# Moving a batch's last value burst into the next step, with later keys' remainder and later division on VectorE, in an attention and expert kernel

## The chip, the cores and the metric

One core of one Trainium2 chip. The metric is the device time of one execution in microseconds, median of the runs shown. The profile is of one further execution.

## The reference

Cross attention, then a layer with eight experts, for 32 batches of 112 rows and 256 columns, context 375 rows, 16 heads of 16:

```
q = split_heads(layernorm(x) @ Wq.T + bq); k, v = split_heads(ctx @ Wk.T + bk), split_heads(ctx @ Wv.T + bv)
scores = einsum(q, k) * scale;  scores = where(mask == 0, -1e10, scores);  probs = softmax(scores)
x = x + (probs @ v) @ Wo.T + bo
x = x + ffn(layernorm(x))      # router, two of eight experts a row, gelu, residual, layernorm
```

Only the attention stage is touched by the change.

## The kernel before, in words

`attention_block` runs a software pipeline over the batches. Step i projects batch i+1 (its turned rows xT, queries Q, keys K0 and K1), finds the largest score of each row for the 16 heads of batch i and projects its values (V01, V2), attends for batch i-1 (scores, exponentials, values), and works on the output of batch i-2 (counted in the code as output, one step behind): OT turns the summed values, VectorE divides by the sums, AT turns again, WO projects. A further batch behind, the second norm (X2) and the router (LG) follow. `split_steps` (line 63) writes the first five and last steps out and loops over the rest by two. Every engine runs its own list of instructions in the order written, and semaphores join the lists, so the order within a step is by hand.

A step has slots n = 0 to 13 on TensorE (lines 839 to 864). This is the order of TensorE in each slot: `attend_scores(n)` (S0 to S11 below: one mask matmul, two score matmuls), `find_max(2n)` for n < 8 (f0, f2, ... below), the value burst `attend_values` when there is one (V0 to V3 below: 12 matmuls of a group of four heads, at n = 4, 7, 10 and 13), `find_max(2n+1)`, and then the jobs of `JOB_AT` (line 197) in the order of `JOBS` (line 190). f has three banks (`NA`), so f(h) waits for VectorE to have taken the maximum of h-3 (line 736). The scores have two (`NS`), so S(n) waits for exponential n-2. All jobs share two PSUM banks `pj`, dealt out in turn by `JOBS` (line 191); `bank_free` (line 704) makes a job wait until what the job two before it in that list left has been read.

VectorE's step (lines 561 to 665): stats_now, then for each n the two maxima 2n and 2n+1 (line 577), xtl at n = 0, the reciprocal of the sums and the product `at` at n = 1 (lines 583, 585), the low half kl of the keys at n = 3 and 4 (line 590), small operations of the norm at n = 5 and 8, and at n = 9 to 11 the weights' remainders, X plus WO (635), its statistics (639) and xt2_lo (643), which empties the bank that f0 of the next step uses.

ScalarE's step (lines 411 to 492): exponential n for each n (421), xth at n = 0, four qf at n = 2 (444), kh0 and kh1 at n = 3 and 4 (453), att at n = 5 (459), two weight conversions at n = 6, values at n = 7 and 8, neg_top at n = 9 with a DMA (483) into the row of `stack` that S0 of the next step waits for (line 755), xt2_hi at n = 11 and, at n = 12, the copy ots of the summed values (488) and the split of the next context (406). V0 of a step waits for ots of the batch before (line 770).

SyncE's queue (lines 272 to 322) writes q, kh and kl to DRAM (296, 298, 302, 307) and, once all have landed, reads them back as `stack` (314), half of it ahead of the wait for S11. f0 of the next step waits for that first half, f8 for the other.

Of the kernel before, what the change touches and what calls it, by code (L numbers as in the profile page):

```python
# [32 lines left out]
B, S, T, D = 32, 112, 375, 256  # L33
# [49 lines left out]
def attention_block(nc, sems, ctx, t, keep_all, rows, w2_halves):  # L83
# [103 lines left out]
    ot = ps("ot", [P, 512], F32)  # L187
    pj = [ps(f"pj{k}", [P, 512], F32) for k in range(2)]

    JOBS = ["xT", "OT", "Q", "K0", "K1", "AT", "V01", "V2", "MT", "WO"]  # L190
    bank = {job: pj[n % 2] for n, job in enumerate(JOBS)}


    turned2 = sa[0][:, 0:HALVES * S]
    logits_out = sa[1][0:S, 0:E]
    WO_AT, X2_AT, LG_AT = 10, 11, 9
    JOB_AT = {"xT": 0, "OT": 0, "Q": 2, "K0": 3, "K1": 4, "AT": 5, "V01": 6, "V2": 7, "MT": 9, "WO": WO_AT}


    loaded = {n: sem("ld_" + n) for n in ("x0", "x", "w", "small", "mask_k", "wo", "fixed")}  # L200
# [198 lines left out]
    @block.scalar  # L399
    def _(act):  # L400
        def split_context(b, u):

            act.wait_ge(ct_in[u], (b // 2 + 1) * 16 if isinstance(b, int) else (b - u) * 8 + 16)
            if not isinstance(b, int) or b >= 2:
                act.wait_ge(done["V2"], b - 1)
            nc.scalar.copy(cth[:, u, :, :].rearrange("p a t -> p (a t)"), ct[:, u, :]).then_inc(ct_hi, 1)  # L406

        split_context(0, 0)
        act.wait_ge(ready, 1)

        def step(i, u, project, find, attend, output, norm, split_next, load_next):
            w = 1 - u
            for n in range(SLOTS + 1):
                if attend and n < SLOTS:

                    act.wait_ge(b_scored[n], i)
                    if n >= RING:
                        act.wait_ge(b_pv[(n - RING) // CH], i)
                    elif not isinstance(i, int) or i >= 2:
                        act.wait_ge(b_pv[(n + SLOTS - RING) // CH], i - 1)  # L420
                    nc.scalar.activation(pt[0:KC, n % RING, :], sbk[n % NS][0:KC, 0:HG * S], ACT.Exp,  # L421
                                         scale=SCORE_SCALE).then_inc(b_exp[n], 1)
                if n == 11 and norm:
                    act.wait_ge(done["X2"], i - 2)
                    reached(act, done["LG"], i - 3)
                    nc.scalar.copy(xt2[:, 0:HALVES].rearrange("p q s -> p (q s)"), turned2).then_inc(xt2_hi, 1)
                if n == 6 and find:

                    act.wait_ge(w_loaded, 16 * i + 16)
                    nc.scalar.mul(w1h[:, i, :], w_in[:, 0, :], WE)  # L430
                    reached(act, w_stored, 16 * i)
                    nc.scalar.mul(w2_out[:, 0, :], w_in[:, 1, :], WE).then_inc(w_hi, 1)
                if n == 0 and project:
                    act.wait_ge(done["xT"], i + 2)
                    reached(act, done["Q"], i + 1)
                    nc.scalar.copy(xth[:].rearrange("p a s -> p (a s)"),
                                   bank["xT"][:, 0:HALVES * S]).then_inc(xt_hi, 1)
                if n == 2 and project:

                    act.wait_ge(done["Q"], i + 2)  # L440
                    reached(act, q_hi, i + 1)
                    for half in range(HALVES):
                        for r in range(2):
                            last = nc.scalar.activation(qf[:, half, r, :], bank["Q"][:, half * S:(half + 1) * S],
                                                        ACT.Identity, scale=parity[:, r:r + 1],
                                                        bias=bq_par[:, half, r:r + 1])
                    last.then_inc(q_biased, 1)
                if n in (3, 4) and project:
                    half = n - 3
                    act.wait_ge(done[f"K{half}"], i + 2)  # L450
                    if not isinstance(i, int) or i >= 1:
                        act.wait_ge(spilled[w], in_spill(i - 1, w))
                    nc.scalar.activation(kh[:, w, half, :], bank[f"K{half}"][:, 0:T], ACT.Identity,
                                         bias=bqk16[:, 1, half:half + 1]).then_inc(k_hi[half], 1)
                if n == 5 and output:
                    act.wait_ge(done["AT"], i - 1)
                    if not isinstance(i, int) or i >= 3:
                        act.wait_ge(done["WO"], i - 2)
                    nc.scalar.copy(att[:].rearrange("p a s -> p (a s)"),
                                   bank["AT"][:, 0:HALVES * S]).then_inc(att_out, 1)  # L460
                if n == 7 and find:
                    act.wait_ge(done["V01"], i + 1)
                    if not isinstance(i, int) or i >= 2:
                        act.wait_ge(b_pv[GROUPS - 1], i - 1)
                    nc.scalar.activation(vt[:, u, 0:2, :, 0:DH],
                                         bank["V01"][0:KC, :].rearrange("p (c h d) -> p c h d", c=2, h=H),
                                         ACT.Copy, scale=1.0 / WS).then_inc(v_out[0], 1)
                if n == 8 and find:
                    act.wait_ge(done["V2"], i + 1)
                    nc.scalar.activation(vt[:, u, 2, :, 0:DH],  # L470
                                         bank["V2"][0:KC, 0:D].rearrange("p (h d) -> p h d", h=H),
                                         ACT.Copy, scale=1.0 / WS).then_inc(v_out[1], 1)
                if n == 9 and find:

                    act.wait_ge(done["MT"], i + 1)
                    reached(act, top_in, i * 16)
                    nc.scalar.mul(neg_top[:], bank["MT"][0:PAIRS, 0:2 * S], -1.0 / TOP_UNIT).then_inc(top_out, 1)
                    act.wait_ge(top_out, i + 1)
                    if not isinstance(i, int) or i >= 2:
                        act.wait_ge(b_scored[SLOTS - 1], i - 1)  # L480
                    if isinstance(i, int) and i == 0:
                        act.wait_ge(unit_set, 1)
                    act.dma_start(stack[96:97, u, :, T:ROW], neg_top[:]).then_inc(top_in, 16)
                if n == SLOTS and attend:

                    act.wait_ge(b_pv[GROUPS - 1], i)
                    reached(act, done["OT"], i - 1)
                    nc.scalar.copy(ots[:], ot[:, 0:GROUPS * S]).then_inc(ot_out, 1)
                if n == SLOTS and isinstance(i, int) and i == -1:
                    split_context(1, 1)  # L490
                if n == SLOTS and split_next and (not isinstance(i, int) or i >= 0):
                    split_context(i + 2, u)

        split_steps(act, step)

    @block.vector
    def _(dve):
# [63 lines left out]
        def step(i, u, project, find, attend, output, norm, split_next, load_next):  # L561
# [9 lines left out]
            for n in range(SLOTS):  # L571
                if n < 8 and find:
                    for h in (2 * n, 2 * n + 1):
# [2 lines left out]
                        dve.wait_ge(a_scored[h], i + 1)  # L576
                        V.tensor_tensor_reduce(sa[h % NA][0:S, 0:T], sa[h % NA][0:S, 0:T], mask_add[:], 1.0, -3.0e38,  # L577
                                               ALU.add, ALU.max, top[:, u, h:h + 1]).then_inc(a_top[h], 1)
                if n == 1 and output:

                    dve.wait_ge(done["OT"], i - 1)
                    o = bank["OT"][0:S, :].rearrange("p (h d) -> p h d", h=H)
# [1 line left out]
                    dve.wait_ge(rs_out, i - 1)  # L584
                    V.tensor_tensor(at[:], o[:, :, 0:DH], rsum[:].to_broadcast([S, H, DH]),
                                    ALU.mult).then_inc(at_out, 1)
                if n in (3, 4) and project:
                    half = n - 3
                    dve.wait_ge(k_hi[half], i + 2)
                    V.scalar_tensor_tensor(kl[:, w, half, :], bank[f"K{half}"][:, 0:T], bqk16[:, 1, half:half + 1],  # L590
                                           kh[:, w, half, :], ALU.add, ALU.subtract).then_inc(k_lo[half], 1)
# [81 lines left out]
    def _(pe):  # L673
# [26 lines left out]
        def step(i, u, project, find, attend, output, norm, split_next, load_next):  # L700
# [3 lines left out]
            def bank_free(job):  # L704
# [14 lines left out]
                if n % 2 == 0:  # L719
                    reached(pe, top_out, i if later else min(i, B))  # L720
                    if not later and i == 0:
                        pe.wait_ge(k_hi[1], 1)
                        pe.wait_ge(k_lo[1], 1)
                else:
                    reached(pe, x2_out, i - 2 if later else min(i - 2, B))
                    reached(pe, v_out[1], i if later else min(i, B))
                    if not later and i == 0:
                        pe.wait_ge(k_hi[0], 1)
                        pe.wait_ge(k_lo[0], 1)

            def find_max(h):

# [28 lines left out]
                              stack[:, w, 2 * g + q, T:ROW], start=False, stop=(q == 1))  # L761
                last.then_inc(b_scored[n], 1)

            def attend_values(g):

                for c in range(CH):
                    pe.wait_ge(b_exp[CH * g + c], i)
                if g == 0:
                    pe.wait_ge(v_out[1], i)
                    reached(pe, ot_out, i - 1)  # L770
                for c in range(CH):
                    for j in range(HG):
                        last = MM(ot[32 * j:32 * j + DV, g * S:(g + 1) * S], vt[:, w, c, HG * g + j, :],  # L773
                                  pt[0:KC, (CH * g + c) % RING, j * S:(j + 1) * S], start=(c == 0), stop=(c == CH - 1),
                                  tile_position=(0, 32 * j))
                last.then_inc(b_pv[g], 1)
# [62 lines left out]
            for n in range(SLOTS + 2):  # L839
                if attend and n < SLOTS:  # L840
                    attend_scores(n)
                if find and n < 8:
                    find_max(2 * n)
                if attend and n >= CH + 1 and n % CH == 1:
                    attend_values(n // CH - 1)
                if find and n < 8:
                    find_max(2 * n + 1)
                for name in JOBS:
# [804 lines left out]
```

## Time and profile before

| | us |
|---|---|
| median of 3 runs | 1222.19 (1217.23 to 1223.35) |
| the profiled execution | 1218.46 |
| its span, first to last instruction | 1216.4 |

The attention stage takes the first 680 us of it. How to read the rows further down: a line of the timeline has the start of an instruction in us from the span's start, its duration, engine, line, operation and tiles, and how many like it were merged; in brackets the idle time of the engine ahead of it and what ended that. Ends of matmuls are modelled, so distances from start to start tell more than durations do.

### The profile page before, as it was taken

The numbers are of one execution on the slowest core, as the hardware profiler recorded it, in microseconds if no ns is written. First come the engines' busy times: TensorE is split into PE (matmuls) and PEld (weight loads), VectorE is DVE, ScalarE is ACT, GpSimd is POOL, SyncE is SP. The second block draws the span as 40 slices with busy tenths as digits, with TensorE's granted clock in tenths as the row PEclk, the third lists the DMA queues.
The fourth block names the chain that finished last, engine by engine and source line by source line (L and its number), as shares of the span: only waits on it lengthen the run. The fifth ranks groups of instructions, "written<-read, shape, count | busy, mean of one in ns | idle before, by whom it ended". The sixth has DMA issues, their size and how long they took to land. (4 is left out here: it accounts for less than half of the span.)

```text
span 1216.4 us, 32469 instructions
## 1 busy us (share of the span) xinstructions
PE 1021.8 (84%) x10470; PEld 799.2 (66%) x10471; DVE 842.3 (69%) x2500; ACT 549.3 (45%) x1241; POOL 432.1 (36%) x428
## 2 busy tenths in 40 slices
PE   2599999999999999999999315999999999999362
PEld 1366666666666666666666214988888888898241
DVE  5677777777787777777776694666666666665268
ACT  1266666666666666666665102333333333333143
POOL 4332323323232323323230043344444444442255
PEclk9699999999999999999999657999999999999686
DMA  9655655655555555556542422111111111120595
GB/s 216 157 155 148 174 146 165 167 157 164 158 169 146 172 151 170 164 150 168 160 143 81 175 110 85 41 47 52 49 46 43 52 49 46 43 53 27 132 225 151
DMA packets 131273, 149.17 MB, mean 123 GB/s; under 512 B 37324, under 2 KB 117016, under 8 KB 130072
## 3 DMA queue, kind: packets, MB, share of 16 engines
q1 hardware_dynamic: 123992, 130.06, 39.0%
q0 software_dynamic: 6720, 18.36, 4.9%
q8 instruction: 28, 0.46, 0.2%
q10 hardware_dynamic: 512, 0.12, 0.1%
q14 instruction: 21, 0.17, 0.0%
HBM read 94.03 MB, written 54.35 MB: 122 GB/s over the span
## 5 line engine op out<-in xcount | busy, mean ns | idle before, releaser
L577 DVE CUSTOM_DVE_ANT_0 sa<-sa,mask_add 112x375 f32<-112x375 f32 x512 | 270.8, 569 | 42.9 <-PE sa L744 41.4
L421 ACT ACTIVATE pt<-sb 125x448 f32<-125x448 f32 x384 | 208.8, 545 | 126.5 <-PE sb L760 99.7
L1283 ACT ACTIVATE g<-hb,b 128x256 f32<-128x256 f32 x280 | 117.3, 470 | 268.6 <-PE hb L1247 268.6
L744 PE MATMUL sa<-stack 96*112 96x375 f16 x512 | 159.1, 343 | 45.9 <-DVE top L577 22.4
L1245 PE MATMUL hb<-xt,w1h 128*128 128x256 f16 x560 | 153.5, 274 | 1.7 <-DVE xt L1306 1.7
L1246 PE MATMUL hb<-xt,w1h 128*128 128x256 f16 x560 | 153.4, 274 | 0.0
L1247 PE MATMUL hb<-xt,w1l 128*128 128x256 f16 x560 | 153.4, 274 | 0.0
L1313 DVE CAST hh<-g 128x512 f16<-128x512 f32 x140 | 68.1, 487 | 122.3 <-ACT g L1283 122.3
L1260 PE MATMUL yb<-w2l,hh 128*128 x560 | 152.6, 273 | 0.0
L1261 PE MATMUL yb<-w2h,hl 128*128 x560 | 152.6, 273 | 0.0
L1259 PE MATMUL yb<-w2h,hh 128*128 x560 | 152.6, 273 | 0.0
L1181 POOL DMA_INDIRECT y<-ys,put_now x70 | 74.4, 1063 | 197.6 <-DVE ys L1327 187.0
L352 POOL TENSOR_TENSOR ctl<-ct,cth 128x750 f16<-128x750 f32 x32 | 51.7, 1617 | 259.3 <-ACT cth L406 259.3
L756 PE MATMUL sb<-mask_t,sel 125*128 125x448 bf16 x384 | 136.5, 355 | 2.4 <-DVE bo_all L658 1.0
L760 PE MATMUL sb<-stack 97*128 97x224 f16 x768 | 137.4, 260 | 0.0
L744 PEld LDWEIGHTS sa<-stack 96*112 96x112 f16 x512 | 63.6, 130 | 88.5 <-DVE top L577 53.9
L773 PE MATMUL ot<-pt,vt 125*17 125x112 f32 x3072 | 98.5, 261 | 17.7 <-ACT pt L421 17.7
L760 PEld LDWEIGHTS sb<-stack 97*128 97x128 f16 x768 | 76.0, 99 | 46.9 <-issue 0.6
L1315 DVE TENSOR_TENSOR hl<-g,hh 128x512 f16<-128x512 f32 x140 | 101.8, 727 | 4.8
L773 PEld LDWEIGHTS ot<-pt,vt 125*17 125x17 f32 x3072 | 67.0, 97 | 43.2 <-issue 43.2
L1172 POOL DMA_INDIRECT xr<-rows,take_now x70 | 70.0, 1001 | 45.9 <-issue 20.3
L577 DVE DVE_READ_ACCUMULATOR2_ANT top<- 112x1 f32 x512 | 72.2, 141 | 0.0
(224 smaller groups left out, 2173.3 us busy)
## 6 DMA issues: line engine op xcount, KB each, us to landing
stack<-spill SPq DMA_DIRECT2D x192, 149.8 KB, 3.1
w_in<-in_w SPq DMA_DIRECT2D x32, 512.0 KB, 4.6
ct<-in_ctxT SPq DMA_DIRECT2D x32, 375.0 KB, 3.3
spill<-kh SPq DMA_DIRECT2D x64, 187.5 KB, 3.3
w_halves<-w_out SPq DMA_DIRECT2D x32, 256.0 KB, 3.3
spill<-qh SPq DMA_DIRECT2D x64, 112.0 KB, 2.5
y<-y SPq DMA_DIRECT2D x16, 448.0 KB, 13.3
spill<-kl SPq DMA_DIRECT2D x32, 187.5 KB, 3.5
```

The source lines that it names most:

```text
L421: nc.scalar.activation(pt[0:KC, n % RING, :], sbk[n % NS][0:KC, 0:HG * S], ACT.Exp, scale=SCORE_SCALE).then_inc(b_exp[n], 1)
L577: V.tensor_tensor_reduce(sa[h % NA][0:S, 0:T], sa[h % NA][0:S, 0:T], mask_add[:], 1.0, -3.0e38, ALU.add, ALU.max, top[:, u, h:h + 1]).then ...
L744: MM(sa[h % NA][0:S, 0:T], stack[0:96, u, h // 2, T + q:T + q + S], stack[0:96, u, h // 2, 0:T], start=True, stop=True).then_inc(a_scored[ ...
L756: MM(sbk[n % NS][:, 0:HG * S].rearrange("p (h s) -> p h s", h=HG), sel[:], mask_t[:, c, :].unsqueeze(1).to_broadcast([KC, HG, S]), start=T ...
L760: last = MM(sbk[n % NS][:, 2 * S * q:2 * S * (q + 1)], stack[:, w, 2 * g + q, KC * c:KC * c + P], stack[:, w, 2 * g + q, T:ROW], start=Fal ...
L773: last = MM(ot[32 * j:32 * j + DV, g * S:(g + 1) * S], vt[:, w, c, HG * g + j, :], pt[0:KC, (CH * g + c) % RING, j * S:(j + 1) * S], start ...
L1245: MM(out, w1h[:, e1, a, cols], xt[:, u, a, :], start=(a == 0), stop=False)
L1246: MM(out, w1h[:, e1, a, cols], xt[:, u, HALVES + a, :], start=False, stop=False)
L1247: last = MM(out, w1l[:, e1, a, cols], xt[:, u, a, :], start=False, stop=(a == HALVES - 1))
L1259: MM(out, hh[:, w, f, tok], w2h[:, e2, f, :], start=(f == 0), stop=False)
L1260: MM(out, hh[:, w, f, tok], w2l[:, e2, f, :], start=False, stop=False)
L1261: last = MM(out, hl[:, w, f, tok], w2h[:, e2, f, :], start=False, stop=(f == FC - 1))
```

## The change

The value burst of the last group of heads leaves slot 13 of a batch's own step and is issued in slot 1 of the next one. With it ScalarE's copy ots goes from n = 12 to n = 3 of the next step, the job OT from slot 0 to slot 4, the reciprocal and the product from n = 1 to n = 5, AT from slot 5 to slot 6 and att from n = 5 to n = 7. VectorE's two kl go from n = 3 and 4 to n = 4 and 5. `JOBS` has a new order, which deals the two banks out anew: OT now takes K0's bank after it, AT that of K1.

```diff
-    JOBS = ["xT", "OT", "Q", "K0", "K1", "AT", "V01", "V2", "MT", "WO"]
+    JOBS = ["xT", "Q", "K0", "K1", "OT", "AT", "V01", "V2", "MT", "WO"]
...
-    JOB_AT = {"xT": 0, "OT": 0, "Q": 2, "K0": 3, "K1": 4, "AT": 5, "V01": 6, "V2": 7, "MT": 9, "WO": WO_AT}
+    JOB_AT = {"xT": 0, "Q": 2, "K0": 3, "K1": 4, "OT": 4, "AT": 6, "V01": 6, "V2": 7, "MT": 9, "WO": WO_AT}
...   ScalarE
+                if n == 3 and output:
+                    act.wait_ge(b_pv[GROUPS - 1], i - 1)
+                    reached(act, done["OT"], i - 2)
+                    nc.scalar.copy(ots[:], ot[:, 0:GROUPS * S]).then_inc(ot_out, 1)
...
-                if n == 5 and output:
+                if n == 7 and output:
                     act.wait_ge(done["AT"], i - 1)
...
-                if n == SLOTS and attend:
-                    act.wait_ge(b_pv[GROUPS - 1], i)
-                    reached(act, done["OT"], i - 1)
-                    nc.scalar.copy(ots[:], ot[:, 0:GROUPS * S]).then_inc(ot_out, 1)
...   VectorE
-                if n == 1 and output:
+                if n == 5 and output:
                     dve.wait_ge(done["OT"], i - 1)
...
-                if n in (3, 4) and project:
-                    half = n - 3
+                if n in (4, 5) and project:
+                    half = n - 4
                     dve.wait_ge(k_hi[half], i + 2)
...   TensorE
-            def attend_values(g):
+            def attend_values(g, made, v):
                 for c in range(CH):
-                    pe.wait_ge(b_exp[CH * g + c], i)
+                    pe.wait_ge(b_exp[CH * g + c], made)
...
-                if attend and n >= CH + 1 and n % CH == 1:
-                    attend_values(n // CH - 1)
+                if attend and n > CH and n < SLOTS and n % CH == 1:
+                    attend_values(n // CH - 1, i, w)
+                if output and n == 1:
+                    attend_values(GROUPS - 1, i - 1, u)
```

## Rows read from the trace of the kernel before

**Rows 1.** The page: span of the profiled execution

```profile
span 1216.4 us, 32469 instructions
```

**Rows 2.** Windows: stretch:length, busy of PE, PEld, DVE, ACT, POOL, granted clock, DMA

```profile
300.00:600.00 300.00, 279.26 (x3272) 202.54 (x3270) 229.97 (x801) 192.26 (x431) 96.20 (x95) 1.00 0.58 162
...
660.00:680.00 20.00, 15.52 (x204) 10.24 (x202) 8.79 (x34) 9.01 (x20) 2.50 (x5) 0.96 0.08 26
```

**Rows 3.** Waits, 300 to 600 us: who for whom, us in total, times, longest

```profile
PEld sa L744 <- DVE top L577: 25.9, 46, 0.7
...
PE ot L773 <- ACT pt L421: 8.0, 15, 0.5
...
PEld sb L756 <- DMA stack<-neg_top: 0.7, 4, 0.2
```

**Rows 4.** Timeline of TensorE over one step, 411 to 431 us

```profile
411.60 0.48 PE L744 MATMUL sa<-stack 96*112 96x375 f16 x2
...
414.55 0.21 PE L694 MATMUL pj<-xth,wh 128*128 128x112 f16 x1
...
415.14 0.35 PE L756 MATMUL sb<-mask_t,sel 125*128 125x448 bf16 x1
...
417.74 0.77 PE L773 MATMUL ot<-pt,vt 125*17 125x112 f32 x24
418.44 0.37 PE L744 MATMUL sa<-stack 96*112 96x375 f16 x1
...
419.61 0.35 PE L756 MATMUL sb<-mask_t,sel 125*128 125x448 bf16 x1
...
420.32 0.36 PE L811 MATMUL pj<-ident,at 112*128 112x112 f32 x2
...
421.81 0.27 PE L694 MATMUL pj<-wh,cth 128*125 128x256 f16 x1
...
429.09 0.36 PE L862 MATMUL sa<-ident,xn 112*128 112x112 f32 x2
429.98 0.77 PE L773 MATMUL ot<-pt,vt 125*17 125x112 f32 x24 [0.53 <-ACT pt L421]
430.68 0.36 PE L756 MATMUL sb<-mask_t,sel 125*128 125x448 bf16 x1
...
431.07 0.48 PE L744 MATMUL sa<-stack 96*112 96x375 f16 x2
```

**Rows 5.** Timeline of VectorE, the same step

```profile
414.65 0.25 DVE L583 RECIPROCAL rsum<-pj 112x16 f32<-112x16 f32 x1
...
415.28 0.55 DVE L577 CUSTOM_DVE_ANT_0 sa<-sa,mask_add 112x375 f32<-112x375 f32 x1
...
415.75 0.59 DVE L577 CUSTOM_DVE_ANT_0 sa<-sa,mask_add 112x375 f32<-112x375 f32 x1
...
418.00 0.61 DVE L590 SCALAR_TENSOR_TENSOR kl<-pj,bqk,kh 128x375 f16<-128x375 f32 x1 [0.59 <-ACT kh L453]
...
430.10 0.39 DVE L643 TENSOR_TENSOR xt<-sa,xt 128x224 f16<-128x224 f32 x1
```

**Rows 6.** Timeline of ScalarE, the same step

```profile
411.33 0.53 ACT L488 COPY ots<-ot 128x448 f32<-128x448 f32 x1 [0.73 <-PE ot L773]
...
415.34 1.45 ACT L444 ACTIVATE qf<-pj,bq_par,parity 128x112 f32<-128x112 f32 x4 [0.90 <-PE pj L696]
...
427.39 0.66 ACTq L483 DMA_DIRECT2D stack<-neg_top  x1
...
429.29 0.54 ACT L421 ACTIVATE pt<-sb 125x448 f32<-125x448 f32 x1 [0.60 <-PE sb L760]
```

**Rows 7.** SyncE's queue: issues in the same step

```profile
422.57 0.57 SPq L307 DMA_DIRECT2D spill<-kl  x1
...
426.51 0.91 SPq L314 DMA_DIRECT2D stack<-spill  x2
```

**Rows 8.** DMA issues by form: KB each, median us from issue to landing

```profile
stack<-spill SPq DMA_DIRECT2D x192, 149.8 KB, 3.1
```

More of the change, by code:

```diff
@@ L721, in bank_free @@
                     if not later and i == 0:
-                        pe.wait_ge(k_hi[1], 1)
-                        pe.wait_ge(k_lo[1], 1)
+                        pe.wait_ge(k_hi[0], 1)
+                        pe.wait_ge(k_lo[0], 1)
                 else:
@@ L727, in bank_free @@
                     if not later and i == 0:
-                        pe.wait_ge(k_hi[0], 1)
-                        pe.wait_ge(k_lo[0], 1)
+                        pe.wait_ge(k_hi[1], 1)
+                        pe.wait_ge(k_lo[1], 1)
             def find_max(h):
@@ L772, in attend_values @@
                     for j in range(HG):
-                        last = MM(ot[32 * j:32 * j + DV, g * S:(g + 1) * S], vt[:, w, c, HG * g + j, :],
+                        last = MM(ot[32 * j:32 * j + DV, g * S:(g + 1) * S], vt[:, v, c, HG * g + j, :],
                                   pt[0:KC, (CH * g + c) % RING, j * S:(j + 1) * S], start=(c == 0), stop=(c == CH - 1),
```

## The prediction

> **What bounds the kernel now.** I read the windows first. From 300 to 600 us TensorE counts 279 us busy, VectorE 230, ScalarE 192, at a granted clock of 1.00 [rows 2]. Ends of matmuls are modelled, so I trust starts. From f0 to the next f0 the step takes 431.07 - 411.60 = 19.47 us [rows 4]; 300 us hold 15 such steps, and the wait ahead of V3 is there 15 times [rows 3]. Next the waits. Two of TensorE's stand out: on VectorE's maxima ahead of an f (25.9 us over the 15 steps on the weight loads alone), and on ScalarE ahead of V3, 8.0 us [rows 3]. From start to start the latter is 0.69 us a step: the two transposes of X2 start at 429.09 and need 0.20, V3 starts at 429.98 [rows 4]. So TensorE's list sets the pace, lengthened by what its instructions wait for, and no engine is full. What decides on the change is which wait each instruction of that list meets in its new place.
>
> All times from here on are us since f0 of a step, that is minus 411.60 before. These stand in the rows: Q 2.95, S3 3.54, V0 6.14, f9 6.84, S5 8.01, AT 8.72, V01 10.21, V3 18.38, next S0 19.08, next f0 19.47 [rows 4].
>
> **Prices.** S costs 0.39 (430.68 to 431.07), an f 0.16 (0.48 for two less the 0.32 of one), a value burst 0.70 (417.74 to 418.44), 0.09 more where an f leads into it, Q 0.60 (414.55 to 415.14), f9 with K1 1.17 (418.44 to 419.61), so K1 0.97 and 0.20 for an f ahead of it [rows 4]; AT and xT are two transposes of 0.10, OT four in 0.43 (an estimate from the same transposes). A maximum occupies VectorE for 0.47 to 0.50, reciprocal and product 0.63 (414.65 to 415.28), kl 0.61 [rows 5]. A maximum starts some 0.5 after its f and releases the f three later 0.05 after its end (an estimate from the pattern of the rows). On ScalarE qf starts 0.80 after Q and takes 1.45, ots 0.53, an exponential 0.59 after its S, 0.54 long [rows 6].
>
> **What the change removes.** V3 and its wait go from the end of the step: 0.70 + 0.69. No instruction is added or dropped.
>
> **Walk through the new step.** f0 at 0, f1 0.16, xT 0.32, S1 0.52, f2 0.91, V3 1.16 to 1.86 (its exponentials are long done), f3 1.86, S2 2.07, f4 2.46. f5 needs maximum 2. That one follows xtl and ends near 2.6, so f5 is at 2.62 and Q at 2.83. V3 is thus absorbed by time that TensorE waited anyway, and Q even starts 0.1 earlier. S3 3.43, f6 3.82, f7 3.98 (without the division ahead of it VectorE is early, the wait there is gone), K0 4.14 to 5.10, S4 5.10, f8 5.49.
>
> V0 waits for ots, now behind qf and exponential 3 in ScalarE's list: qf 3.63, exponential 4.96, ots 5.40 to 5.93. V0 starts at 6.08 in place of 5.74: 0.34 lost. kh0, behind ots, comes at 5.83 and is no matter. f9 6.78, K1 6.98 to 7.95.
>
> OT needs K0's bank, so kl0, which now stands behind maxima 8 and 9. Maximum 9 starts 0.53 after f9, at 7.31, kl0 at 7.78 to 8.39. OT starts at 8.46: **0.51 lost**. It ends at 8.89; S5 8.89 (8.01 before), f10 9.28, f11 9.44, S6 9.60, f12 9.99, f13 10.45 after maximum 10.
>
> AT needs the product and K1's bank, so kl1. VectorE has maximum 10 at 9.78, 11 at 10.26, reciprocal and product 10.76 to 11.4, kl1 11.38 to 11.99. AT starts at 12.05 where TensorE was ready at 10.66: **1.39 lost**. Queued behind it are V01, S7, f14 and all the rest, and VectorE and ScalarE run dry in turn. V01 starts at 12.25, before 10.21: from here on everything is 2.04 later. att at n = 7 lands just as V2 wants the bank, no loss.
>
> The Trainium skill's page Perfetto Trace Analysis, Optimizing Tensor Performance, says that matmul groups rotating through different banks let the emptying of one overlap the matmuls of the next. By that rule OT would cost nothing, since K1's matmuls lie between it and K0, and the sum would be some 15 us smaller. The walk goes against it, as kl0 stands behind a maximum that itself waits for f9; no trace yet shows which holds.
>
> **The end of the step.** Without V3, S0 could follow X2: 17.69 + 2.04 = 19.73. But f0 needs xt2_lo, whose end was 430.49, so 18.89 + 2.04 = 20.93 [rows 5]; hence f0 not before 20.97. And S0 needs the DMA of neg_top, issued at 15.79 + 2.04 = 17.83 [rows 6]. Its landing is not shown. It was waited for 4 times of 15 at S0, 3.3 after its issue [rows 3, 4], so 3.3 is the upper end (f0 at 21.51, all of V3's gain lost); below 2.75 it doesn't count, as xt2_lo is later. Between, I take 2.9: S0 20.72, f0 21.11. The new step is **21.1, 1.64 longer**. V3 leaving the end gains only about 0.4 of its 1.39, its cover being the chain exponential 11, xt2_hi, xt2_lo.
>
> **Other queues.** SyncE's kl issue was at 10.97 with kl0 and kl1 long done; kl1 now ends at 11.99, so it is issued at 12.1, 1.1 later. The last read of the first half of `stack` was issued at 15.4 and landed at about 15.4 + 3.1 = 18.5 [rows 7, 8]; it moves to 19.6, still ahead of f0 at 21.1. Its cover is the longer step itself: were the step below 19.7, f0 would wait for this. GpSimd and the query writes move by -0.1.
>
> **Sum.** Steps 2 to 30 have both projection and output: 29 x 1.64 = 47.6. Step 31 has no kl1, about 1.0. The other edge steps keep their chains, 0. 1218.46 (span 1216.4 [rows 1] and 2.1 around it) + 48.6 = **1267**. The median of the runs is 3.7 above the profiled execution, within what the range takes in. Bounds of the landing: 1263 to 1279.
>
> **Rivals.** *Faster: the waits are covered.* If VectorE got through kl0, division and kl1 before TensorE asks, only the removals count: 0.69 at V3 and a part of the 1.7 a step (25.9 / 15) that weight loads wait for maxima [rows 3]. The floor is the DMA chain, unchanged in length: last landing 18.5, so at best 0.9 a step, 29 x 0.9 = 26: 1192. For it: VectorE idles 0.59 ahead of kl0 [rows 5] and has 70 us of 300 free. Against: the idle comes from waiting for TensorE's own results, and AT stands only one S and two f behind f11. It decides if the wait at AT stays under 0.3. Chance 0.06.
>
> *No difference.* The wait at AT shrinks to that of the product ending on time, and gain and loss meet within 6 us: 1222. Chance 0.04.
>
> *Half.* One of the two new waits is as computed and the other covered, for instance OT free as the rule has it and AT's wait near 0.6: 0.8 a step, 1243. Chance 0.09.
>
> *The clock.* The granted clock was 1.00 in the steady stage and 0.96 in the stretch where TensorE counted 15.5 of 20 us busy [rows 2]; the new step counts about 18.2 of 21.1, 17.2 of 20. At 0.96 TensorE's 17.5 of work a step would stretch by 0.7: 1288. The skill's page TensorE: Matmul & The Clock Gate, Part 1, says that an idle engine's clock is halved and sustained work frees it; by it several short waits in a step leave the clock at the level of 2.4 GHz. Chance 0.04.
>
> *The change doesn't do what it says*: excluded, the new order stands in the lists of all three engines.
>
> **How the numbers follow.** The forecast, 1267 with its own range 1254 to 1280 (each of some eight handoffs may be off by 0.05, and the landing), has 0.77. From 1243 to 1281 it and the half case lie, over 8 in 10; the faster, the equal and the clock case are left out. A measurement of this kernel tells about 0.5% from no change, 6 us: faster 0.07, same 0.05, slower 0.88.
>
> **What would show it.** In the new profile: f0 to f0 near 21.1; a wait of about 1.4 ahead of AT (L811 before) ended by VectorE's kl, one of about 0.5 ahead of OT ended by kl, none at V3 in slot 1, V0 waiting for ots; VectorE idle over 1 us ahead of maximum 10; f0 released by xt2_lo or the DMA of neg_top; clock 1.00. A step under 20.3, or AT going without a wait, would make it wrong.

## The result, and the profile after

The changed kernel takes 1319.21 us (1310.34 to 1322.76, 4 runs) against 1221.79 for the kernel before on the same chip: ratio 1.081, 95% interval 1.077 to 1.085. Slower was forecast, but by 45 us and not by 97, and 1319 lies outside the range. The profiled execution took 1310.34, its span 1308.4, 92.0 above that of [rows 1]. From f0 of step 2 to f0 of step 31 it takes 656.4 us in place of 565.5, so 90.9 of the 92.0 are in the 29 steps that the sum was made over.

One step of TensorE in the changed kernel, the counterpart of [rows 4]:

```profile
419.29 0.53 PE L744 MATMUL sa<-stack 96*112 96x375 f16 x2 [0.71 <-DVE xt L643]
...
420.51 0.77 PE L773 MATMUL ot<-pt,vt 125*17 125x112 f32 x24
421.82 0.37 PE L744 MATMUL sa<-stack 96*112 96x375 f16 x1 [0.54 <-DVE top L577]
...
423.29 0.21 PE L694 MATMUL pj<-xth,wh 128*128 128x112 f16 x1
...
425.94 0.32 PE L744 MATMUL sa<-stack 96*112 96x375 f16 x1
426.54 0.77 PE L773 MATMUL ot<-pt,vt 125*17 125x112 f32 x24 [0.28 <-ACT ots L452]
427.24 0.37 PE L744 MATMUL sa<-stack 96*112 96x375 f16 x1
...
428.98 0.62 PE L790 MATMUL pj<-ident,ots 128*112 128x128 f32 x4 [0.41 <-DVE kl L590]
...
432.65 0.38 PE L811 MATMUL pj<-ident,at 112*128 112x112 f32 x2 [1.32 <-DVE kl L590]
...
440.34 0.35 PE L756 MATMUL sb<-mask_t,sel 125*128 125x448 bf16 x1
...
441.70 0.50 PE L744 MATMUL sa<-stack 96*112 96x375 f16 x2 [0.81 <-DVE xt L643]
```

The step is 441.70 - 419.29 = 22.41 us (22.2 and 22.4 in turn). V3 (420.51) waits for nothing. The waits at V0 (426.54), OT (428.98) and AT (432.65) are where the prediction put them, with the releasers it named. But f3 (421.82), behind V3, waits 0.54 for a maximum, and Q (423.29) starts 4.00 after f0 where the walk had 2.83. So about 1.15 us are lost before Q. VectorE in the same step (counterpart of [rows 5]):

```profile
418.84 0.39 DVE L643 TENSOR_TENSOR xt<-sa,xt 128x224 f16<-128x224 f32 x1
419.87 1.38 DVE L570 COPY stats_now<-stats 112x6 f32<-112x6 f32 x1 [0.63 <-PE sa L744]
421.16 0.54 DVE L577 CUSTOM_DVE_ANT_0 sa<-sa,mask_add 112x375 f32<-112x375 f32 x1
...
430.29 0.56 DVE L577 CUSTOM_DVE_ANT_0 sa<-sa,mask_add 112x375 f32<-112x375 f32 x1 [1.46 <-PE sa L744]
...
431.27 0.25 DVE L583 RECIPROCAL rsum<-pj 112x16 f32<-112x16 f32 x1
...
431.90 0.60 DVE L590 SCALAR_TENSOR_TENSOR kl<-pj,bqk,kh 128x375 f16<-128x375 f32 x1
```

A copy of six numbers a row, stats_now, takes 1.38 us. The first maximum stands behind it. Over all steps, in the changed kernel (durations in ns: least, median, greatest):

```profile
L570 DVE COPY stats_now<-stats x32: 161/1404/1491, 104.1 to 771.9; 112x6 f32<-112x6 f32 x32
```

In the kernel before the same 32 copies took 160 to 176 ns. What runs beside it is ctl, GpSimd's part of the split of the next context (the low half, made from ScalarE's high half cth), in the changed kernel's timeline of GpSimd:

```profile
419.61 1.61 POOL L352 TENSOR_TENSOR ctl<-ct,cth 128x750 f16<-128x750 f32 x1 [7.83 <-ACT cth L406]
```

It ends at 421.22; the copy ends at 421.25. So it is in each of the 28 steps that have a ctl: the copy ends 0.02 to 0.03 behind it. In the four edge steps without ctl the copy is short. Before, ctl began about 1.06 after f0 and the copy was over at 0.65. ctl follows ScalarE's cast cth, and cth used to stand behind ots, which waited for V3. The change took ots away from there, so cth and ctl come earlier; and it holds f0, for which the copy waits, back until xt2_lo. The two now meet.

Who waits for whom, changed kernel, 300 to 600 us (counterpart of [rows 3]; total, times, longest; 13 steps):

```profile
PE pj L811 <- DVE kl L590: 17.1, 13, 1.3
...
PE sa L744 <- DVE xt L643: 9.9, 13, 0.8
...
PE pj L790 <- DVE kl L590: 5.3, 13, 0.4
...
PE ot L773 <- ACT ots L452: 3.6, 13, 0.3
```

There is a second thing: not all steps are 22.3. Of the 29, five take 23.9 to 24.1. In windows of the changed kernel (columns as in [rows 2]):

```profile
273.40:276.80 3.40, 3.40 (x18) 2.93 (x15) 0.95 (x4) 0.00 (x0) 1.18 (x2) 0.50 0.25 72
...
300.00:600.00 300.00, 251.49 (x2843) 176.54 (x2842) 215.21 (x690) 166.75 (x373) 79.57 (x78) 0.99 0.49 137
```

The granted clock is at its lower level (0.50, 1.2 GHz) for a stretch of 3.4 us, five times in the regular steps, and always over V01: each of the five begins 0.2 to 0.4 us behind the start of AT, the end of its wait. Every one of the 29 steps has that wait, and only in five does the stretch follow it; what picks them is not shown.

### The profile page after: what moved, and what is told of

Its sections match the earlier page's. It is cut to its first block and busy times, and to the rows that moved or that the text cites. A ratio compares the mean times of both kernels' runs of the same rounds, so it can differ in the third digit from the quotient of the medians.

```text
span 1308.4 us, 32440 instructions
## 1 busy us (share of the span) xinstructions
PE 1049.8 (80%) x10470; PEld 806.2 (62%) x10471; DVE 878.8 (67%) x2500; ACT 551.6 (42%) x1241; POOL 433.6 (33%) x428
## 5 line engine op out<-in xcount | busy, mean ns | idle before, releaser
L367 POOL TENSOR_TENSOR qm<-qf,keep 128x448 f32<-128x448 f32 x32 | 36.3, 1134 | 150.6 <-ACT qf L444 150.6
```

## The experiments

They ran on three chips. The kernel before took 1232.34 us on the first (the copy ahead of ctl, the collision, kl later and kl as before), 1229.21 on the second (ctl waits, the division, the rearrangement) and 1222.39 on the third (the rest). An unedited run of it on the second is there to say why:

> The kernel before without any edit, for a trace on the chip of these runs. Both theories: step 19.5 us, or up to 0.3 longer where transfers land later on this chip; copy stats_now 0.17.

Measured: 1231.99, step 19.7 and less regular than 19.47, as S0 and now and then f0 wait for their DMAs. The copy takes 0.17 in the median, as expected, but five of the 32 take 0.63 to 1.56. In these five ctl starts 0.4 us behind f0 or earlier, four times where f0 had waited for its DMA; in all other steps ctl starts 0.58 or more behind f0 and the copy is short. So the two meet in the kernel before as well, when f0 is late. So I compare steps (median of 20, f0 to f0) and quote ratios beside them. The changed kernel's step is 22.3.

**The copy ahead of ctl.** In the changed kernel each step's copy moves ahead of the wait for f0; a bn_stats of two columns takes its place and carries the waits.

```diff
+            if norm:
+                dve.wait_ge(st_out, i - 2)
+                reached(dve, n_made, i - 3)
+                V.tensor_copy(stats_now[:], stats2[:]).then_inc(st_taken, 1)
             if find:
...
                 dve.wait_ge(a_scored[0], i + 1)
             if norm:
-                dve.wait_ge(st_out, i - 2)
-                reached(dve, n_made, i - 3)
-                V.tensor_copy(stats_now[:], stats2[:]).then_inc(st_taken, 1)
+                V.bn_stats(spare[:], bo_all[:, 0:2])
```

> The changed kernel with the copy stats_now issued ahead of the wait for f0 in place of behind it (a small bn_stats takes its old place and carries the waits). Theory: the copy takes 1.40 us only because GpSimd's split of the context (ctl) is running when it starts and the two shut each other out; issued at about -0.1 us, before ctl starts at 0.27, it takes 0.17. Then the first maximum starts near 0.7 in place of 1.82, the step is 1.1 shorter (22.3 to 21.2) and the profiled execution falls by about 33 us, by up to 40 if the dips of the granted clock go with it: 1270 to 1280. Rival (the copy is slow of itself, from waiting for the statistics' write): it still takes 1.4 us wherever it stands, and the time moves by less than 5 us. Rival (the copy is covered by TensorE's list): it gets short and the time stays at 1310.

Measured: step 21.2, profiled 1274.8, ratio 1.035 (1.029 to 1.041). The copy in this run, and one step of it, ScalarE's cth, VectorE's copy, GpSimd's ctl and VectorE's bn_stats:

```profile
L567 DVE COPY stats_now<-stats x32: 159/160/1499, 106.3 to 737.7; 112x6 f32<-112x6 f32 x32
```

```profile
233.56 0.83 ACT L407 CAST cth<-ct 128x750 f16<-128x750 f32 x1
...
234.28 0.17 DVE L567 COPY stats_now<-stats 112x6 f32<-112x6 f32 x1 [0.19 <-issue]
...
234.47 1.61 POOL L353 TENSOR_TENSOR ctl<-ct,cth 128x750 f16<-128x750 f32 x1 [7.82 <-ACT cth L407]
234.61 0.16 DVE L573 BATCH_NORM_STATS2 spare<-bo_all 112x6 f32<-112x2 f32 x1 [0.15 <-PE sa L747]
```

Now the copy is first and short. That ctl starts 0.02 behind its end is no sign that the copy held ctl: ctl starts 0.08 behind the end of cth (234.39), and 0.08 is the median of that distance in every run, except where the wait for the copy is added. So the runs show ctl holding the copy and not the reverse. The bn_stats, 0.16 long, runs in the midst of ctl and isn't held, here and in all 27 steps where it does so: being small and on VectorE isn't enough to be shut out. Both rivals fall: the copy is not slow of itself, and it was on the path.

**ctl waits for the copy.** Nothing moved or taken away, one wait added on GpSimd ahead of ctl.

```diff
             pool.wait_ge(ct_hi, b + 1)
+            if taken is not None:
+                pool.wait_ge(st_taken, taken)
...
-                    split_context(i + 2, u)
+                    split_context(i + 2, u, i - 1 if not isinstance(i, int) or i >= 2 else None)
```

> The changed kernel with one wait added on GpSimd: ctl starts only when VectorE has made the copy stats_now. Nothing is moved and nothing is taken away. Theory (the two shut each other out): the copy falls from 1.40 to about 0.17 us, the first maximum starts near 0.7, the step falls from 22.3 to 21.2, and the ratio to the kernel before from 1.081 to about 1.045, where the kernel with the copy moved ahead had 1.035. ctl starts at 0.8 in place of 0.27 and K0 still finds it done. Rival (something else delays the copy, such as VectorE's own write of the statistics): the copy stays at 1.40, and an added wait can only cost.

Measured: step 21.1 and 21.4 in turn, ratio 1.041 (1.037 to 1.045), as expected. The copies of this run:

```profile
L572 DVE COPY stats_now<-stats x32: 160/172/173, 104.5 to 738.5; 112x6 f32<-112x6 f32 x32
```

An added wait makes the kernel 1.0 us a step faster. This is the plainest proof that ctl held the copy.

**The collision put into the kernel before.** cth goes ahead of ots at the end of ScalarE's step.

```diff
-                if n == SLOTS and attend:
...
-                    nc.scalar.copy(ots[:], ot[:, 0:GROUPS * S]).then_inc(ot_out, 1)
...
                     split_context(i + 2, u)
+                if n == SLOTS and attend:
...
+                    nc.scalar.copy(ots[:], ot[:, 0:GROUPS * S]).then_inc(ot_out, 1)
```

> The kernel before with one exchange on ScalarE at the end of a step: the cast of the next context (cth) ahead of the copy ots. ctl then starts about 1.2 us earlier, at -0.2 in place of 1.06, and is running when the copy stats_now comes at 0.48. Theory: the copy waits for ctl's end at about 1.4 and takes some 0.9 us instead of 0.17, the step grows by 0.6 to 0.9, 29 steps by 17 to 26 us: 1236 to 1244 profiled. Rival (not ctl): the copy keeps 0.17 and the time stays within 3 us of 1218.

Measured: ratio 1.003 (1.001 to 1.006), 5 us between the medians, a quarter of what was expected. The copy took 0.44 us in the median, as ctl started earlier than I had reckoned (0.63 before f0 and not 0.2) and was often nearly over. Where they met in full, VectorE's line and GpSimd's:

```profile
447.65 1.01 DVE L570 COPY stats_now<-stats 112x6 f32<-112x6 f32 x1 [1.00 <-PE sa L744]
```

```profile
447.02 1.61 POOL L352 TENSOR_TENSOR ctl<-ct,cth 128x750 f16<-128x750 f32 x1 [7.26 <-ACT cth L406]
```

448.66 against 448.63: again the copy ends with ctl. The mechanism holds, my size for it did not. How much of the 5 us is the copies' is not shown: ots comes later too, f0 waits for the read back of the stack in 8 of some 15 steps (4.7 us), and there is no trace of the kernel before on that chip.

**Only kl later, in the kernel before.**

```diff
-                if n in (3, 4) and project:
-                    half = n - 3
+                if n in (4, 5) and project:
+                    half = n - 4
```

> The kernel before with only the two kl moved from n = 3 and 4 to n = 4 and 5 on VectorE. Here AT's bank is that of K0 and V01's that of K1, so V01 waits for the second kl, which ends near 10.5 in place of 9.4; V01 stood at 10.2. Theory: 0.2 to 0.4 us a step, 6 to 12 us in all: 1225 to 1231, a small part of the 92 us. Rival (the late kl is the main cost, through the write and read back of the stack): 1 us a step or more, 1248 or above.

Measured: ratio 1.004 (1.001 to 1.007), 6.1 us between the medians and 1 to 8 us by the interval, the low end of the expected 6 to 12. V01 waits 10.4 us in 15 steps for kl. The later kl alone is cheap; its cost in the changed kernel is made by the bank that OT and AT share with the keys.

**kl as before, in the changed kernel.** The same two lines the other way round.

> The changed kernel with the two kl put back to n = 3 and 4. OT then finds its bank free (saves 0.5) and AT waits for the product alone (saves 0.5 to 0.6). Theory: 1.0 to 1.1 us a step less, 29 to 32 us: about 1280, with stats_now still at 1.4. Rival (AT's wait is the product's, not the key's): less than 0.5 a step, 1295 or above.

Measured: step 21.2, 1.15 less, profiled 1264.7, ratio 1.028 (1.023 to 1.034). The step is about as expected; the time is 15 us below the expected 1280, some 8 of it from the clock. The wait at OT is gone, that at AT is 0.7 and ends with the product (TensorE, 300 to 600 us):

```profile
PE pj L811 <- DVE at L585: 9.9, 14, 0.7
PE sb L756 <- DMA stack<-neg_top: 9.3, 14, 1.3
```

The second line is new: S0 waits for the DMA of neg_top, 0.7 a step. The copy is still long. There is no dip of the clock in the regular steps.

**Division and second kl ahead of maxima 10 and 11.**

```diff
             for n in range(SLOTS):
-                if n < 8 and find:
-                    for h in (2 * n, 2 * n + 1):
...
                 if n == 5 and output:
...
+                if n == 5 and project:
+                    half = 1
...
+                if n < 8 and find:
+                    for h in (2 * n, 2 * n + 1):
...
+                if n == 4 and project:
+                    half = 0
```

> The changed kernel with reciprocal, product and second kl issued ahead of maxima 10 and 11 in place of behind them. VectorE idles 1.46 us there now. Theory: the product and kl are done near 10.3 on the walk's scale, TensorE waits a little at f13 for maximum 10 (0.5 more) and not at all at AT (1.39 less), so 0.8 to 0.9 us a step less: 22.3 to 21.4, ratio about 1.055. Rival (the wait at AT is only shifted to the maxima, as VectorE has the same work to do): within 0.3 us a step of the changed kernel.

Measured: step 21.3, 1.0 less, ratio 1.034 (1.030 to 1.038), more than the 0.8 to 0.9 and 1.055 expected, as the dips went too. No wait is left at AT, TensorE waits some 0.6 a step more for maxima (20.7 us in 14 steps in place of 11.1 in 13), and again there is no dip of the clock in the regular steps, though the copy is as long as ever.

**Both cures together**, kl as before and the copy first.

> The changed kernel with both edits that each gave about 1.15 us a step: the two kl back at n = 3 and 4, the copy ahead of ctl. Theory (separate terms on one path): together 2.3, step 22.3 to 20.0, ratio 1.015 to 1.025. Rival (the DMA of neg_top, already waited for with the kl alone, takes a part back): step 20.2 to 20.6, ratio 1.025 to 1.04.

Measured: step 20.0, ratio 1.013 (1.010 to 1.015). 22.3 less 1.15 and 1.15: the terms add, and the neg_top DMA takes only some 0.2 a step. The ratio is a little under the range of the theory.

**The changed kernel again**, on another chip.

> The changed kernel without any edit, for its granted clock on another chip. Theory (the dips of the clock come with the 1.3 us wait at AT together with the long copy): 4 to 10 dips of 3.4 us within the stage, each worth 1.7, steps of 22.3 otherwise, 1305 to 1325. Rival (they belonged to that chip): none or one, 1300 to 1310.

Measured: 1315.8, regular steps 22.2 and 22.4 to the hundredth, and nine of the 29 at 23.8 to 24.1, with the clock at 0.50 for 3.4 us in each (one more dip comes early, in step 2):

```profile
482.30:485.70 3.40, 3.40 (x20) 2.65 (x22) 0.80 (x4) 0.28 (x1) 1.03 (x2) 0.50 0.32 87
```

AT starts at 481.88 there, behind its wait of 1.31. So the dips belong to the kernel and not to one chip. In the regular part they came five and nine times in its two traces, three times and once where only the copy was cured, so the long copy isn't needed for them, and not at all in the three changed kernels whose wait at AT is 0.7 or less. It needn't be AT: the rearranged kernel below, with no wait there, has three, each behind a wait of 1.45 to 2.1 at S0 or f0. The kernel before has one on the second chip and one with the collision put in, both behind a wait of 1.2 at f0. In all these traces, from 95 us to the end of the stage, each such dip began within 1.8 us of the end of a TensorE wait of 1.2 to 2.1. That a long wait brings them is the reading that fits; it wasn't tried by itself, and most such waits bring none.

**A rearrangement that keeps the burst in slot 1.** ots at n = 1, OT just ahead of K1, division at n = 4, kl, AT and att as before, the copy first.

```diff
-    JOBS = ["xT", "Q", "K0", "K1", "OT", "AT", "V01", "V2", "MT", "WO"]
-    JOB_AT = {... "K1": 4, "OT": 4, "AT": 6, ...}
+    JOBS = ["xT", "Q", "K0", "OT", "K1", "AT", "V01", "V2", "MT", "WO"]
+    JOB_AT = {... "K1": 4, "OT": 4, "AT": 5, ...}
...
```

> The value burst of the last group stays in slot 1 of the next step, as in the changed kernel, but ots is copied at n = 1, OT stands between V0's slot and K1, the division comes at n = 4 ahead of the second kl, kl at n = 3 and 4, AT at slot 5 and att at n = 5 as before, and the copy stats_now is made ahead of ctl. Theory (all of the loss is in the four waits of the walk and the copy): no new wait is left on TensorE; the step is bound by the DMA of neg_top and by xt2_lo at 19.0 to 19.1 us in place of 19.47, 0.4 us a step, 12 us in all, ratio 0.988 to 0.993. Rival (moving the burst costs by itself, because TensorE has no idle time in slot 1): the step is 19.5 to 20.1, ratio 1.00 to 1.03.

Measured: ratio 1.002 (0.999 to 1.004), step 19.7: neither faster nor slower, where 0.988 to 0.993 was expected. That lies in the rival's range, but its reason, a cost of the burst in slot 1, isn't what the trace has: V3 waits for nothing, AT starts 8.68 after f0, as before the change, and nothing waits at OT or AT. But at the end of the step (300 to 600 us):

```profile
PEld sb L759 <- DMA stack<-neg_top: 21.3, 15, 2.3
```

S0 waits 1.2 to 1.4 us a step for the DMA of neg_top. What the burst gave has turned into that wait. The DMA is issued 15.75 after f0 and S0 starts 3.4 later, so the upper bound of the prediction, 3.3 to its landing, was the right one here. In the changed kernel S0 doesn't wait for it: the DMA is issued at 438.45 and S0 starts at 440.34, so it landed within 1.89. ScalarE's line there:

```profile
438.45 0.66 ACTq L488 DMA_DIRECT2D stack<-neg_top  x1
```

What differs is how close it stands behind SyncE's reads of `stack`, 150 KB each. From the issue of the last of them to its own issue are 2.6 us in the changed kernel, 1.15 with both cures, 0.66 with kl as before and 0.25 here; from its issue to its landing 1.8, 2.1, 2.7 and 3.3 (medians of 20 steps). That the reads hold it up fits these; it wasn't tried by itself.

**The same with neg_top earlier**, MT in slot 8 and neg_top at n = 8.

```diff
-    JOB_AT = {... "MT": 9, ...}
+    JOB_AT = {... "MT": 8, ...}
...
-                if n == 9 and find:
+                if n == 8 and find:
```

> The rearranged kernel with MT in slot 8 and neg_top at n = 8, so that its DMA is issued about 0.4 us earlier. In the rearranged kernel S0 waits 1.3 us a step for that DMA and nothing else of the four new waits is left. Theory (the DMA of neg_top is what took the place of V3): the step shortens by 0.3 to 0.4, ratio 0.983 to 0.995. Rival (the read back of the stack holds f0 as well, landing near 19.4): less than 0.15 us a step, ratio 0.997 to 1.004.

Measured: 1213.88 us against 1222.39, ratio 0.993 (0.991 to 0.995), step 19.0; S0's wait falls:

```profile
PEld sb L759 <- DMA stack<-neg_top: 13.2, 14, 1.2
```

This one beats both kernels, the one before by 0.7%. Its control, the same two lines in the kernel before:

> The kernel before with MT in slot 8 and neg_top at n = 8 alone. S0 there stands behind V3 and waits for the DMA in some steps only, 0.2 us at most. Theory: within 0.3%, ratio 0.996 to 1.001. Rival (a chip on which that DMA lands late gains already without the burst moved): 0.990 to 0.996.

Measured: ratio 1.000 (0.998 to 1.002). The two lines alone gain nothing; the gain needs them together with the rearrangement. That moved the burst, OT, the division and the copy at once, and which of these it needs was not tried.

## Why the prediction was wrong

- *V3 absorbed in slot 1*: right, no wait there. That the wait for f5 would vanish and Q start at 2.83: wrong in this kernel (4.00), right once the copy was cured.
- *V0 waits 0.34 for ots*: right. f8 at 425.94 to V0 at 426.54 is 0.60, less 0.25.
- *OT waits 0.51*: right. From f9 at 427.24, with 1.17 for it and K1, to OT at 428.98 are 0.57 of waiting, and the trace has the wait in each of its 13 steps: kl0 stood behind a maximum, as the walk had it. With kl in its old place the same two banks cost OT nothing. By the Trainium skill's page Perfetto Trace Analysis, Optimizing Tensor Performance, groups that rotate through banks overlap with the emptying; with kl in its old place the trace agrees; in the changed kernel it doesn't, as the emptying comes too late.
- *AT waits 1.39*: right, 1.32 by the trace's own count.
- *f0 held by xt2_lo or by neg_top, 21.11*: right in kind. xt2_lo held it, so the lower bound, 20.97, was the one: the 2.9 taken for the landing of neg_top was too much, it took under 1.9. With the copy cured the step was 21.2, so the walk was some 0.2 short elsewhere, and that 21.1 comes so near is in part luck.
- **The step that failed** is *Other queues*. "GpSimd and the query writes move by -0.1" looked at GpSimd's work on the queries, and gave ctl no price. In fact cth was freed from behind ots and f0, the trigger of the copy, came later relative to it, so ctl, which used to start 0.4 behind the copy's end, now starts 0.2 to 0.3 ahead of its start and holds it till ctl is over. The term missing from the sum is 40.2 us for the 32 copies in place of 5.5, 34.7 us, 1.15 to 1.2 a step. The Trainium skill, page SBUF — State Buffer, section Who interferes with whom, states that a copy on VectorE can take the pair of ports it shares with GpSimd, that this is a lock held for the whole instruction, and that the order of issue decides who blocks. The meetings shown above, all with ctl first, agree with it in that the copy ends with ctl; that the copy in its turn holds GpSimd, no run here shows. I had not looked for it, since the trace before has no such meeting in its regular steps.
- *The clock*, held at 0.04 and priced by the mean of a stretch: it did come. Five dips of 3.4 us cost 1.6 to 1.7 each, 8 us in the profiled execution; the three other runs, 5 to 12 us longer, have a mean granted clock of 0.926 to 0.932 against its 0.940, so they probably had more. The Trainium skill's page TensorE: Matmul & The Clock Gate, Part 1, says that an idle engine's clock is halved, and I had taken that to clear a step of short waits; the trace has dips in steps whose longest wait is 1.3 to 1.5 us, so that reading was wrong, and the measurement decides.

Sum: 29 x 1.64 = 47.6, the copies 34.7, the clock 8: 90, against 90.9 measured. Two experiments bear out the middle term: with the copy short the step is 1.0 to 1.1 less, 29 to 32 us. The first term holds two errors that nearly cancel (see f0 above).

## What to carry to other kernels

When an instruction is moved, list what stood behind it in its queue as well: that work starts earlier, and may meet another engine's work that it used to miss. Look for short VectorE copies within a microsecond of a GpSimd instruction, and say what each costs if the other comes first. A wait that is removed at the end of a loop body is worth only what the next one in line leaves, here a 3.5 KB DMA; cure that with it, or nothing shows.

## What the runs showed of the hardware

A copy of 112x6 numbers takes 0.17 us alone and up to 1.56 when it comes while a GpSimd tensor_tensor of 1.61 runs, and ends 0.03 behind it (spans on GpSimd are rough). In the trace the time stands as the copy's duration, not as idle time ahead of it: VectorE looks busy. A bn_stats of two columns in the midst of the same tensor_tensor keeps its 0.16. A 3.5 KB DMA landed 1.8 us after its issue where the last 150 KB read before it was 2.6 us old, and 3.3 where it was 0.25 us old. The granted clock fell to its lower level in single stretches of 3.4 us of steps where TensorE counts 84% busy (251 of 300 us) and has no wait above 1.5 us.
